# Spreading the reciprocal roots of four norms: fp32 matmuls in place of two one-pass halves

**Profiler page.** One profiled execution on the slowest core, in us unless ns is written; L12 is line 12 of the kernel. 1 busy time (PEld: TensorE's weight loads), 2 busy tenths in 40 slices (PEclk: granted clock), 3 DMA queues, 4 the chain that ended last, 5 costly groups with the idle time before them and its releaser, 6 DMA issues.

```text
span 453.6 us, 5638 instructions
## 1 busy us (share of the span) xinstructions
PE 382.5 (84%) x1670; PEld 211.2 (47%) x1670; DVE 336.3 (74%) x696; ACT 326.9 (72%) x587; POOL 169.0 (37%) x160
## 2 busy tenths in 40 slices
PE   1666636778777899989999998999989999999992
...
DMA packets 10350, 8.19 MB, mean 18 GB/s; under 512 B 832, under 2 KB 9808, under 8 KB 10192
## 3 DMA queue, kind: packets, MB, share of 16 engines
...
## 4 chain that ended last, share of the span: by engine, by line
PE 58%; DVE 17%; ACT 10%; issue 8%; POOL 2%; DMA 2%; SPq 0%; POOLq 0%; DVEq 0%; ACTq 0%
PE p L1363 12%; PE p L1348 10%; PE p L1315 6%; PE p L1275 3%; PE p L1294 3%; PE p L1188 3%; PE p L1350 3%; PE p L1269 2%; PE p L1286 2%; ACT ztok L508 2%; DMA xtok<-x 2%; PE p L1207 2%; DVE prod L1063 2%; DVE p L986 2%; PE p L1241 2%
## 5 line engine op out<-in xcount | busy, mean ns | idle before, releaser
L415 POOL TENSOR_TENSOR prod<-prod 128x512 f32<-128x512 f32 (+1 forms) x48 | 70.7, 1482 | 66.4 <-DVE prod L1063 65.0
L458 ACT ACT_TABLE_LOAD x53 | 68.0, 1283 | 1.7 <-PEq L1558 0.7
L1348 PE MATMUL p<-h,w 128*128 128x512 f32 x192 | 64.7, 462 | 0.2 <-ACT kv L652 0.2
L1363 PE MATMUL p<-he,wt 128*128 128x512 f32 x128 | 61.8, 600 | 0.0
L694 ACT ACTIVATE he<-p,be_c 128x512 f32<-128x512 f32 x64 | 42.3, 687 | 25.4 <-PE p L1350 13.4
L1063 DVE TENSOR_TENSOR prod<-p,kv 128x512 f32<-128x512 f32 x64 | 40.6, 684 | 7.4 <-PE p L1315 7.3
L1348 PEld LDWEIGHTS p<-h,w 128*128 128x128 f32 x192 | 35.0, 190 | 14.4 <-issue 7.6
L1315 PE MATMUL p<-attn,spread 128*128 128x512 f32 x128 | 39.2, 439 | 0.3 <-DVE prod L1063 0.3
L1020 DVE TENSOR_TENSOR prod<-p,kv 128x1024 f32<-128x1024 f32 x32 | 37.3, 1216 | 1.4 <-ACT kv L652 1.4
L1269 PE MATMUL p<-xg,wcm 128*128 128x512 f32 x96 | 31.7, 466 | 6.9 <-DVE df L935 2.3
L1275 PE MATMUL p<-kk,wt 128*128 128x512 f32 x64 | 32.4, 610 | 1.1 <-DVE kk L992 0.9
...
## 6 DMA issues: line engine op xcount, KB each, us to landing
...
```

The source lines that it names most:

```text
L415: g.tensor_tensor(a, a, b, ALU.add).then_inc(s_add, 1)
L458: a.preload_act_table_set(functions)
L1348: t.matmul(ps("pre", 8 * j + e)[:, :], w1[:, wp, e * C:e * C + C], h2[j % 2][:, hp, :], start=(wp + hp == 0), stop=False)
L1363: t.matmul(ps("moe", j)[:, :], wt[:, W_2 + e * C:W_2 + e * C + C], he[:, (8 * j + e) % 3, :], start=False, stop=(e == E - 1)).then_inc(s_m ...
```

**Old kernel.**

- median of 3 runs: 453.79 us (453.76 to 454.44)
- the profiled execution's own time: 455.38 us
- span of its records: 453.6 us
- mean granted TensorE clock: 0.924
- TensorE (PE) busy: 382.5 us, 84%
- VectorE (DVE) busy: 336.3 us, 74%
- ScalarE (ACT) busy: 326.9 us, 72%
- GpSimd (POOL) busy: 169.0 us, 37%
- chain that ended last: PE 58%, DVE 17%, ACT 10%, issue 8%

**Task.**

```python
x = x + rwkv(layernorm(x))       # norm, k/v/r projections, WKV scan, norm, squared-relu MLP
x = x + ffn(layernorm(x))        # attention over the 8 rows, norm, top-2 router,
                                 # 8 experts (gelu), norm
def _layernorm(x, g, b):
    m = mean(x); v = mean(square(x - m))
    return (x - m) * rsqrt(v + eps) * g + b
```

**Patch.** The spread uses fp32 operands. Only one row, the root itself, is selected; the second exponential, which hid the odd rows, and VectorE's subtraction are gone, and TensorE waits for ScalarE's exponential instead. ScalarE now also waits until the spread of the chunk before is done, since its result has one buffer for each norm. The lists of ScalarE, VectorE, TensorE and GpSimd and the banks in HOME are laid out anew; their entries are the same steps, without ln_parts.

```diff
-        log_v, r_hi = (
-            {s: sqr[s][:, 128 * i:128 * i + 128].bitcast(dt) for s in "cahe"}
-            for i, dt in enumerate((F32, F32R)))
-        r_parts = {s: sb("r_parts_" + s, [128, 128], F32R)[:, :] for s in "cahe"}
-        select = sb("select", [128, TILES, 128], F32R)
+        log_v = {s: sqr[s][:, 0:128] for s in "cahe"}
+        r = {s: sb("r_" + s, [128, 128])[:, :] for s in "cahe"}
+        select = sb("select", [128, TILES, 128])
...
         HOME = {
-            "xT": "06532640",
-            "xlT": "10145144",
+            "xT": "06217522",
+            "xlT": "17124327",
...
                 act.wait_ge(s_lnr[st], j + 1)
-                a.activation(ps(variance[st], j)[:, 128:256], log_v[st], ACT.Exp, scale=-0.5)
-                a.activation(r_hi[st], log_v[st], ACT.Exp, scale=-0.5,
-                             bias=cst[:, K_HIDE:K_HIDE + 1]).then_inc(s_re[st], 1)
+                after(act, s_rstd[st], j)
+                a.activation(r[st], log_v[st], ACT.Exp, scale=-0.5).then_inc(s_re[st], 1)
...
-            def ln_parts(j, st):
-                dve.wait_ge(s_re[st], j + 1)
-                v.tensor_tensor(r_parts[st], ps(scales[st], j)[:, 128:256], r_hi[st], ALU.subtract).then_inc(s_parts[st], 1)
...
-                pe.wait_ge(s_parts[st], j + 1)
+                pe.wait_ge(s_re[st], j + 1)
                 for i in range(TILES):
-                    ins = t.matmul(ps(variance[st], j)[:, 128 * i:128 * i + 128], select[:, i, :], r_parts[st],
+                    ins = t.matmul(ps(variance[st], j)[:, 128 * i:128 * i + 128], select[:, i, :], r[st],
                                    start=True, stop=True)
...
-        select[32 * i:32 * i + 2, i, :] = 1.0
+        select[32 * i, i, :] = 1.0
```

More of the change, by code:

```diff
@@ L236, in build @@
         HOME = {
-            "xT": "06532640",
-            "xlT": "10145144",
[L239 to L264, removed]
+            "xT": "06217522",
+            "xlT": "17124327",
+            "zT": "21216676",
+            "k": "36027573",
+            "v": "57446722",
+            "r": "45354314",
+            "cc": "77544234",
+            "cv": "63271417",
+            "hid": "17615023136227733456457043045405",
+            "mlp": "70103414",
+            "ac": "13200000",
+            "av": "00144677",
+            "q": "10260247",
+            "kq": "05442751",
+            "vq": "25604111",
+            "sc": "66666147",
+            "sT": "56640140",
+            "aT": "54562740",
+            "ex": "3362536201416364624567253636363670136262373731014624624154130751",
+            "out": "04222044",
+            "hv": "06237132",
+            "lg": "67555657",
+            "mk": "00456133",
+            "pre": "0404270405545605554131361071607260262506215720710427032764032756",
+            "moe": "12553614",
+            "ev": "07135401",
+            "oT": "27155532",
+            "bo": "0",
         }
@@ L430, in _ @@
[L430 to L434, removed]
@@ new lines, in _ @@
+            at_add(1, 0); at_add(1, 1); tm_bv(5); tm_aacarry(5); tm_df(5); cm_xs(4); ex_out(0); at_add(1, 2)
+            at_add(1, 3); at_add(1, 4); at_add(1, 5); at_add(2, 0); at_add(2, 1); at_add(2, 2); at_add(2, 3)
+            at_add(2, 4); at_add(2, 5); at_hlo(1); tm_kcarry(6); tm_bm(6); tm_am(6); at_hlo(2); tm_dcarry(6)
+            tm_bb(6); tm_dl(6); at_add(3, 0); tm_bv(6); at_add(3, 1); tm_aacarry(6); tm_df(6); at_add(3, 2)
+            cm_xs(5); at_add(3, 3); at_add(3, 4); at_add(3, 5); ex_out(1); at_add(4, 0); at_add(4, 1); at_add(4, 2)
@@ L446, in _ @@
+            ex_out(5); ex_out(6); ex_out(7)
         @block.scalar
@@ new lines, in _ @@
+            cm_tanh(0); tm_a(3); tm_b(3); cm_relu(0, 0); cm_relu(0, 1); tm_lnq(4); cm_relu(0, 2); tm_lnd(3)
+            cm_relu(0, 3); tm_r12(4); tm_z(4); tm_alpha(3); tm_alpha1(3); tm_th(3); ln_square(0, "a"); cm_prev(1, 1)
+            ln_keep(0, "a"); ln_square(1, "c"); ln_rstd(0, "a"); ln_rstd(1, "c"); ln_keep(1, "c"); cm_prev(1, 0)
+            tm_xlT(4); tm_zT(4); at_qkv(0, 0); at_qkv(0, 1); cm_xhi(1); at_qkv(0, 2); cm_tanh(1); cm_relu(1, 0)
+            cm_relu(1, 1); cm_relu(1, 2); ln_square(2, "c"); cm_relu(1, 3); ln_keep(2, "c"); cm_prev(2, 0)
@@ new lines, in _ @@
+            tm_thr(4); ln_rstd(2, "c"); cm_prev(2, 1); tm_xT(5); tm_a(4); tm_b(4); ln_square(1, "a")
+            ln_keep(1, "a"); tm_lnd(4); cm_xhi(2); at_st(0); ln_rstd(1, "a"); tm_r1(5); cm_tanh(2); at_exp(0)
+            tm_alpha(4); tm_lnq(5); cm_relu(2, 0); cm_relu(2, 1); tm_alpha1(4); tm_th(4); at_attn(0); tm_r12(5)
+            cm_relu(2, 2); cm_relu(2, 3); tm_z(5); at_qkv(1, 0); at_qkv(1, 1); at_qkv(1, 2); tm_xlT(5); tm_zT(5)
+            tm_xT(6); at_st(1); ln_square(2, "a"); ln_rstd(2, "a"); tm_a(5); cm_prev(3, 1); tm_b(5)
@@ new lines, in _ @@
+            ln_square(0, "h"); ln_square(3, "c"); at_exp(1); ln_rstd(0, "h"); ln_rstd(3, "c"); tm_lnd(5)
+            ln_keep(3, "c"); ln_keep(2, "a"); cm_prev(3, 0); at_hhi(0); at_attn(1); cm_xhi(3); at_qkv(2, 0)
+            at_qkv(2, 1); at_qkv(2, 2); at_mask(0); ex_gelu(0, 0); ex_gelu(0, 1); ex_gelu(0, 2); cm_tanh(3)
+            ex_gelu(0, 3); tm_th(5); tm_alpha(5); tm_r1(6); at_st(2); tm_alpha1(5); tm_lnq(6); tm_thr(5)
+            ex_gelu(0, 4); ex_gelu(0, 5); ex_gelu(0, 6); ex_gelu(0, 7); at_exp(2); ln_keep(0, "e")
@@ new lines, in _ @@
+            ln_square(0, "e"); tm_r12(6); ln_rstd(0, "e"); ln_square(4, "c"); ln_keep(4, "c"); cm_relu(3, 0)
+            ex_affine(0); cm_relu(3, 1); tm_z(6); at_attn(2); ex_store(0); ln_rstd(4, "c"); cm_relu(3, 2)
+            cm_relu(3, 3); cm_prev(4, 0); cm_xhi(4); ln_square(1, "h"); cm_relu(4, 0); ln_rstd(1, "h")
+            cm_relu(4, 1); at_hhi(1); tm_r1(7); cm_prev(4, 1); tm_xlT(6); tm_zT(6); tm_xT(7); ln_square(3, "a")
+            ln_keep(3, "a"); tm_lnq(7); cm_tanh(4); ln_rstd(3, "a"); ln_square(2, "h"); at_mask(1); cm_relu(4, 2)
@@ new lines, in _ @@
+            cm_relu(4, 3); ln_rstd(2, "h"); tm_r12(7); tm_a(6); ex_gelu(1, 0); at_qkv(3, 0); at_hhi(2)
+            ex_gelu(1, 1); at_qkv(3, 1); tm_thr(6); tm_b(6); ex_gelu(1, 2); ex_gelu(1, 3); tm_z(7); ex_gelu(1, 4)
+            tm_lnd(6); at_st(3); at_qkv(3, 2); at_exp(3); ex_gelu(1, 5); ex_gelu(1, 6); ex_gelu(1, 7); at_attn(3)
+            at_mask(2); ln_square(4, "a"); tm_th(6); ex_gelu(2, 0); tm_alpha(6); ln_rstd(4, "a"); tm_alpha1(6)
+            ex_gelu(2, 1); ln_keep(4, "a"); ln_keep(1, "e"); ln_square(1, "e"); at_qkv(4, 0); at_qkv(4, 1)
@@ new lines, in _ @@
+            at_qkv(4, 2); cm_prev(5, 1); ln_rstd(1, "e"); ex_gelu(2, 2); ln_square(5, "c"); ln_keep(5, "c")
+            cm_prev(5, 0); ex_affine(1); ex_gelu(2, 3); ex_gelu(2, 4); at_st(4); ln_rstd(5, "c"); at_exp(4)
+            ln_square(3, "h"); ex_store(1); ex_gelu(2, 5); ex_gelu(2, 6); ex_gelu(2, 7); at_attn(4); cm_xhi(5)
+            ln_keep(2, "e"); ln_square(2, "e"); cm_tanh(5); cm_relu(5, 0); cm_relu(5, 1); cm_relu(5, 2)
+            ln_rstd(2, "e"); cm_relu(5, 3); ln_rstd(3, "h"); ex_affine(2); at_hhi(3); tm_xlT(7); tm_zT(7)
@@ new lines, in _ @@
+            ln_square(5, "a"); ln_square(4, "h"); ex_store(2); ln_keep(5, "a"); at_mask(3); ln_rstd(5, "a")
+            ln_rstd(4, "h"); tm_thr(7); ex_gelu(3, 0); at_hhi(4); tm_a(7); at_qkv(5, 0); tm_b(7); at_qkv(5, 1)
+            at_qkv(5, 2); at_mask(4); tm_lnd(7); ex_gelu(3, 1); ex_gelu(3, 2); ex_gelu(3, 3); tm_th(7); tm_alpha(7)
+            at_st(5); tm_alpha1(7); ex_gelu(3, 4); ex_gelu(3, 5); at_exp(5); ex_gelu(3, 6); cm_prev(6, 1)
+            ex_gelu(3, 7); ln_square(6, "c"); ex_gelu(4, 0); at_attn(5); ln_keep(6, "c"); ln_rstd(6, "c")
@@ new lines, in _ @@
+            cm_prev(6, 0); ln_square(7, "c"); cm_xhi(6); ln_keep(7, "c"); ex_gelu(4, 1); cm_tanh(6); cm_relu(6, 0)
+            cm_relu(6, 1); ln_rstd(7, "c"); ex_gelu(4, 2); ln_keep(3, "e"); ln_square(3, "e"); cm_xhi(7)
+            cm_relu(6, 2); cm_relu(6, 3); ln_rstd(3, "e"); cm_prev(7, 0); ln_square(5, "h"); cm_relu(7, 0)
+            cm_relu(7, 1); cm_relu(7, 2); cm_prev(7, 1); cm_tanh(7); ln_square(6, "a"); cm_relu(7, 3); ex_affine(3)
+            ln_rstd(6, "a"); ln_keep(6, "a"); ln_rstd(5, "h"); ex_store(3); ex_gelu(4, 3); ln_square(7, "a")
@@ new lines, in _ @@
+            at_qkv(6, 0); at_hhi(5); at_qkv(6, 1); ln_rstd(7, "a"); ln_keep(7, "a"); at_qkv(6, 2); at_mask(5)
+            at_qkv(7, 0); at_qkv(7, 1); ex_gelu(4, 4); at_st(6); at_qkv(7, 2); ex_gelu(4, 5); at_exp(6); at_st(7)
+            ex_gelu(4, 6); at_attn(6); ex_gelu(4, 7); ex_gelu(5, 0); at_exp(7); ex_gelu(5, 1); ex_gelu(5, 2)
+            ln_keep(4, "e"); at_attn(7); ln_square(4, "e"); ex_gelu(5, 3); ln_square(6, "h"); ex_gelu(5, 4)
+            ln_rstd(6, "h"); at_hhi(6); ex_gelu(5, 5); ex_gelu(5, 6); ln_square(7, "h"); ex_gelu(5, 7)
@@ new lines, in _ @@
+            ln_rstd(7, "h"); at_mask(6); ln_rstd(4, "e"); at_hhi(7); ex_gelu(6, 0); ex_gelu(6, 1); ex_affine(4)
```

(154 more changed lines are left out.)

309 lines of the change are left out of this document (50 added, 259 removed).

**Estimate beforehand.** TensorE was taken to bound the kernel from 115 to 440 us. Spreads adding 12.6 us, less 2 us in start-up and tail and 2.5 us of recovered idle, gave about +8 us: 461.8 us, range 456 to 467 us.

**Outcome.**

| | before | changed |
|---|---|---|
| median (4 runs each) | 454.12 us (453.76 to 456.30) | 460.64 us (459.45 to 461.89) |
| profiled execution: time, span | 455.38, 453.6 us | 461.72, 459.8 us |
| TensorE busy, idle in the span | 382.5, 71.1 us | 393.7, 66.1 us |
| VectorE, ScalarE busy | 336.3, 326.9 us | 328.7, 336.4 us |

A forecast was written before the change was run, and what follows sets the result against it.

The forecast's parts named there:

- That TensorE bounds the main stretch: From 115 to 440 us TensorE, busy 308.28 of 325 us, sets the time; VectorE and ScalarE are busy 247 and 237 us.
- The price of an fp32 spread: On TensorE, four fp32 matmuls of 128 columns take 0.86 us instead of 0.40, about 0.45 us more per spread.
- The term of 12.6 us for 28 spreads: Added TensorE time from 115 to 440 us: 28 spreads, each longer by about 0.45 us.
- 2 us in start-up and tail: Gain from shorter norm latency where TensorE stands idle: four norms before 115 us and one in the tail.
- 2.5 us of recovered idle: Part of TensorE's 16.7 us of idle from 115 to 440 us, regained since freer helpers let it start earlier.
- the 4.5 forecast: The whole gain from relieving ScalarE and VectorE: 2 us in start-up and tail plus 2.5 us of idle between.
- the forecast of +8 us: Whole kernel: 12.6 us added, less 2 and 2.5 us regained, giving 461.8 us; chance of slower 0.84.
- the 9 us given for each: Work removed over 32 norms: exponentials of 0.28 us on ScalarE, subtractions of 0.29 us on VectorE.
- their rival: New lists and banks with relieved helpers recover 15 us from main-stretch idle and start-up, about 451 us; chance of faster 0.11.

**Why the prediction was right, and where its terms were off.**

**Main cause.** TensorE was almost full, and the fp32 spreads take more of its time than the relief of ScalarE and VectorE gives back. In the traces TensorE is busy for 393.7 us in the changed kernel against 382.5 us before, 11.2 us more, and idle for 66.1 against 71.1 us, 5.0 us less. With the old lists the steps can be told apart. The relief alone, with one-pass spreads, took the kernel from 455.08 to 447.65 us, 7.4 us faster. The fp32 spreads on top of it took it to 459.25 us: 11.6 us, for 11.8 us of busy time. Together that is the ratio 1.0088 (1.0058 to 1.0118), so the arithmetic by itself makes the kernel slower.

**In the changed kernel this cause is not the only one.** With the new lists and one-pass spreads the time was 460.46 us, 12.8 us more than with the old lists and the same arithmetic (447.65 us). So either of the two, the fp32 spreads or the new lists, takes the relieved kernel from 447.65 us to 459 or 460 us, and both together (ratio 1.0117, 1.0082 to 1.0152) take it hardly further.

**That TensorE bounds the main stretch** was read from 308.28 busy us of 325. Doubling every spread in the changed kernel bears it out: 27.5 us of matmuls cost 23.9 us (22 us by the ratios). But it isn't the only bound: the relief of the helpers, which takes nothing from TensorE's list, was worth 7.4 us.

**The price of an fp32 spread** was forecast at 0.86 us against 0.40, from a 512-column fp32 matmul of 0.86 us. The chain shows 0.89 us, and all 32 spreads together keep TensorE busy for 37.8 us instead of 23.9, 0.43 us more for each, where 0.45 us was forecast. The Trainium skill, FP8 and Floating Point Precision, section TensorE Precision Notes, says that true fp32 takes four passes through the array. The trace nearly agrees for 512 columns: 0.86 us in fp32, and three one-pass matmuls in 0.69 to 0.70 us, 0.23 us each, a factor of 3.7. In the kernel before:

```profile
389.53 0.70 PE p L1348 x3
```

For the spreads, with 128 columns, it would have misled: 0.89 against 0.40 us is a factor of 2.2.

**The term of 12.6 us for 28 spreads** was near what all 32 cost once the helpers were relieved, 11.6 us. But it isn't a constant. With the helpers still loaded, the fp32 spreads alone cost 7.0 us (455.08 to 462.04 us), for 13.4 us of busy time.

**Relief and cost do not add.** The relief of ScalarE and VectorE was given as 2 us in start-up and tail and 2.5 us of recovered idle. Measured alone it is 7.4 us. The reason named, that it pays where TensorE is idle, fits in part: 3.1 us were gained by 202 us, where TensorE had idled most, but 3.4 us more came between there and 407 us, where it was almost full. With fp32 spreads in place the same relief was worth only 2.8 us (462.04 to 459.25 us). The effects measured alone, 7.4 us faster and 7.0 us slower, would leave the time of the kernel before; together they made it 4.2 us slower. The idle time of TensorE, in one trace of each kernel, shows why. It was 71.1 us before, 67.0 us with the relief alone, 65.2 us with the fp32 spreads alone, and 66.3 us with both: each takes 4 to 6 us of idle time, and both together take no more, as it is the same idle time. The other 3.3 us of the relief are less busy time of TensorE for the same matmuls (379.2 against 382.5 us); what brings them is not shown. So it depends on the order how far a term was off. With the relief first the terms are 7.4 us against the 4.5 forecast, and 11.6 against 12.6; with the spreads first they are 7.0 against 12.6, and 2.8 against 4.5. Either way the forecast of +8 us was about 4 us too high for the arithmetic, with the old lists.

Two counts behind these terms were off by little. Only three of the spreads lie in the start-up (12 matmuls before 115 us), not four, and one in the tail. And the exponential that went is the longer one, of 386 ns, while the one that stays grew from 281 to 310 ns; ScalarE's busy time fell by 7.8 us and VectorE's by 9.5 us, near the 9 us given for each.

**The new lists** were given no term, and their rival (they recover more than the matmuls add, about 451 us) did not come about: on top of the fp32 arithmetic they add 1.3 us by the ratios (1.0117 against 1.0088), which can't be told from zero. That this was so little is luck. The lists do cost 12.8 us when the spreads are cheap, and they hide the cost of the spreads, which is 11.6 us with the old lists and nothing that can be told from noise with the new ones. So in the changed kernel TensorE's time and a second limit stand at almost the same height. With the new lists, one-pass spreads left the last attention output at 402.87 us, where fp32 spreads had it at 402.00 us. Behind it one-pass spreads leave 55.5 us to the end of the span, with TensorE busy for 45.6 of them; with the old lists and the same arithmetic it was 45.2 us, with 36.0 busy. So of the 12.2 us by which the span is longer with the new lists, 10.3 stand behind the last attention output, 9.6 of them TensorE's work. The added 14 table loads are not the limit: without them the changed kernel took 459.97 us, and 461.03 us with one-pass spreads. Shortening GpSimd's sums took 2.7 us off, within the noise of both. What exactly orders the stretch ahead of 402 us, and whether the order of steps or the banks do it, stays open; its chain mixes VectorE, GpSimd and TensorE.
